# Value tiles and the second half of the keys projected during the first DRAM round trip

### What does this kernel compute?

```python
def reference(x, ctx_768, g_xattn, g_ffn, ...):   # x: 1 x 2048 x 256, ctx: 1 x 1601 x 192, 16 heads of 16
    q = layernorm(x) @ Wq.T + bq
    k = ctx @ Wk.T + bk
    v = ctx @ Wv.T + bv
    attn = softmax(einsum('bihd,bjhd->bhij', q, k) * SCALE)
    x = x + tanh(g_xattn) * (einsum('bhij,bjhd->bihd', attn, v) @ Wo.T + bo)
    # then a gated feed-forward, 256 -> 704 -> 256, on rounded activations and weights
    x = x + tanh(g_ffn) * ffn(layernorm(x))
    return x
```

### Which lines change?

START is put in another order: all 13 value tiles, the query tile of the other half and the four key tiles of the other half follow on the first 7 tiles, where the warming matmuls were. Only the 12 tiles of query blocks 1 to 3 are left between the chunks. The chunks of group 1 are split: 6 follow on those of group 0, the other 6 stand between the first score matmuls (`qk`). SyncE stores parts 5 to 13, brings in the first maxima, loads groups 2 and 3 as soon as parts 5 to 9 are in DRAM, and stores the parts 14 and 15 (queries of block 3) behind these loads.

```diff
-WARM, WARM_LOAD, WARM_X, WARM_H = 14, 54, 44, 48
+WARM, WARM_X, WARM_H = 14, 44, 48
...
-        LATER = [("q", 1, 0)] + [("k", 1, c) for c in range(4)]
+        START += [("v", kt, 0) for kt in range(KT)]
+        START += [("q", 1, 0)] + [("k", 1, c) for c in range(4)]
+        WAITING = len(START)
         for n in range(1, NB):
-            LATER += [("t", 0, n), ("t", 1, n), ("q", 0, n), ("q", 1, n)]
-        VALUES = [("v", kt, 0) for kt in range(KT)]
-        START += LATER + VALUES
+            START += [("t", 0, n), ("t", 1, n), ("q", 0, n), ("q", 1, n)]
         SB = 4
         HOST = 5
+        READY1, STORED = 10, 14
+        ALONE = 6
...
-            for i in range(HOST, len(PARTED)):
+            for i in range(HOST, STORED):
                 parts_to_dram(i)
             shift(0, 0)
-            all_in_dram(len(PARTED))
+            all_in_dram(READY1, HOST)
             for g in (2, 3):
                 load_q(0, g)
                 load_k(g)
+            for i in range(STORED, len(PARTED)):
+                parts_to_dram(i)
+            all_in_dram(len(PARTED))
...
-                if i == FIRST:
+                if i == FIRST + 7:
                     for n in range(1, 4):
                         sqrt_var(n)
...
-            keep_warm(WARM_LOAD, 7)
+            for i in range(FIRST, WAITING):
+                start_tile(i)
...
-            for chunks, tiles, at0 in (([(0, 0, c) for c in range(NCH)], LATER, FIRST),
-                                       ([(0, 1, c) for c in range(EARLY)], VALUES, FIRST + len(LATER))):
-                for k, chunk in enumerate(chunks):
-                    max_chunk(*chunk)
-                    for i in range(len(tiles) * k // len(chunks), len(tiles) * (k + 1) // len(chunks)):
-                        start_tile(at0 + i)
+            chunks = [(0, 0, c) for c in range(NCH)] + [(0, 1, c) for c in range(ALONE)]
+            count = len(START) - WAITING
+            for k, chunk in enumerate(chunks):
+                max_chunk(*chunk)
+                for i in range(count * k // len(chunks), count * (k + 1) // len(chunks)):
+                    start_tile(WAITING + i)
             pe.wait_ge(evac, len(START))
             pe.wait_ge(consts, 10)
-            for kt in range(LAG):
-                step(0, 0, kt, None, [])
+            for c in range(ALONE, EARLY):
+                max_chunk(0, 1, c)
+                for i in range(GH * LAG * (c - ALONE) // (EARLY - ALONE), GH * LAG * (c + 1 - ALONE) // (EARLY - ALONE)):
+                    qk(0, 0, i // GH, i % GH)
```

### What did one profiled run look like?

How to read it: one execution, slowest core, us unless ns; L and a number is a source line. 1 busy time by engine, 2 the same in 40 slices (tenths; PEclk the granted TensorE clock), 3 DMA queues, 4 the chain that set the end, 5 groups by cost and what they waited for, 6 DMA issues and landing times.

```text
span 724.2 us, 14754 instructions
## 1 busy us (share of the span) xinstructions
PE 686.3 (95%) x5988; PEld 313.1 (43%) x5988; DVE 615.3 (85%) x784; ACT 532.8 (74%) x971; POOL 132.9 (18%) x121
## 2 busy tenths in 40 slices
PE   5958999999999999999999999999999999998985
PEld 4824453443434343443434343434434344557473
DVE  5658677899999999999999999998999985668868
ACT  1414337888888888888888888888888876655962
POOL 9913373000000000000000000000000031301825
PEclk7979998999999999999999999999999999999999
DMA  9694359101010101101010101011000001000003
GB/s 257 165 139 153 108 130 148 40 11 25 10 33 10 25 12 31 32 8 32 13 26 9 32 11 24 18 25 32 10 11 10 4 10 49 9 2 1 0 2 117
DMA packets 27262, 32.33 MB, mean 45 GB/s; under 512 B 11997, under 2 KB 18910, under 8 KB 27194
## 3 DMA queue, kind: packets, MB, share of 16 engines
q1 hardware_dynamic: 26122, 29.02, 17.6%
q0 software_dynamic: 560, 2.16, 1.2%
q10 hardware_dynamic: 512, 0.20, 0.2%
HBM read 20.37 MB, written 10.08 MB: 42 GB/s over the span
## 4 chain that ended last, share of the span: by engine, by line
PE 83%; DVE 6%; ACT 5%; DMA 3%; issue 2%; SPq 0%; POOL 0%; DVEq 0%; ACTq 0%
PE PS L764 33%; PE PS L752 25%; PE PS L738 14%; PE PS L704 3%; PE PS L822 2%; DVE mx L982 1%; DMA KS<-k_scr 1%; PE PS L717 1%; ACT U L595 1%; ACT probs L606 1%; PE PS L710 1%; ACT V L654 1%; DVE xn L939 1%; PE PS L690 1%; PE PS L711 1%
## 5 line engine op out<-in xcount | busy, mean ns | idle before, releaser
L606 ACT ACTIVATE probs<-PS 128x512 f32<-128x512 f32 (+1 forms) x832 | 447.6, 596 | 79.1 <-PE PS L752 66.3
L982 DVE TENSOR_REDUCE mx<-PS 128x2 f32<-128x1024 f32 x384 | 460.7, 1220 | 40.6 <-PE PS L738 37.2
L764 PE MATMUL PS<-probs,V 128*32 128x256 f32 (+1 forms) x3328 | 263.6, 392 | 0.0
L752 PE MATMUL PS<-QS,KS 64*128 64x512 f32 (+1 forms) x832 | 219.9, 493 | 6.7 <-ACT probs L606 6.2
L738 PE MATMUL PS<-KS,QS 62*128 62x512 f32 (+1 forms) x1024 | 180.0, 368 | 11.0 <-DMA KS<-k_scr 7.5
L752 PEld LDWEIGHTS PS<-QS,KS 64*128 64x128 f32 (+1 forms) x832 | 83.8, 179 | 181.8 <-ACT probs L606 160.9
L764 PEld LDWEIGHTS PS<-probs,V 128*32 128x32 f32 (+1 forms) x3328 | 67.3, 108 | 134.9 <-ACT probs L606 113.1
L738 PEld LDWEIGHTS PS<-KS,QS 62*128 62x128 f32 x1024 | 96.0, 189 | 26.9 <-DVE mx L982 10.5
L516 POOL TENSOR_TENSOR big<-U,R 128x512 f32<-128x512 f32 x15 | 19.2, 1280 | 468.0 <-DMA R<-r_scr 468.0
L717 PE MATMUL PS<-ident 128*128 128x128 f32 x320 | 38.7, 285 | 1.8 <-POOL ident L444 1.8
L717 PEld LDWEIGHTS PS<-ident 128*128 128x128 f32 x320 | 38.4, 201 | 2.6 <-POOL ident L444 1.8
(11 more groups left out here) (148 smaller groups left out, 388.3 us busy)
## 6 DMA issues: line engine op xcount, KB each, us to landing
KS<-k_scr SPq DMA_DIRECT2D x24, 200.1 KB, 10.9
q_scr<-probs SPq DMA_DIRECT2D x16, 256.0 KB
QS<-q_scr SPq DMA_DIRECT2D x32, 128.0 KB, 3.0
k_scr<-probs SPq DMA_DIRECT2D x6, 400.0 KB
x_sb<-in_x SPq DMA_DIRECT2D x4, 512.0 KB, 10.6
QS<-q_scr SPq DMA_DIRECT2D x32, 64.0 KB, 2.3
out<-xn SPq DMA_DIRECT2D x16, 128.0 KB, 1.8
R<-r_scr SPq DMA_DIRECT2D x60, 32.0 KB, 1.8
```

Of the source, the lines that this page charges most:

```text
L606: act.activation(probs[0:r, (KT * g + kt) % PRING, j, :], PS[0:r, (GH * q + j) % SCR, :], ACT.Exp, scale=SCALE).then_inc(exp_done, 1)
L752: pe.matmul(PS[0:r, i % SCR, :], KR[r0:r0 + HALF, PAIRS * g + p, P * kt:P * kt + r], QR[r0:r0 + HALF, g, p, :], start=True, stop=True).the ...
L764: mm = pe.matmul(PS[32 * j:32 * j + 32, SCR, c0:c0 + QB // 2], V[0:r, kt, GH * g + j, :], probs[0:r, (KT * g + kt) % PRING, j, c0:c0 + QB ...
L982: dve.tensor_reduce(top[:, p, :, t], PS[:, bank:bank + 2, :], AX.X, ALU.max).then_inc(mx_reduced, 1)
```

### How long did it take before?

| What | Value |
|---|---|
| median of 3 runs | 731.51 us |
| the profiled execution, its span | 726.04 us, 724.2 us |
| TensorE busy, share of the span | 686.3 us, 95% |
| TensorE busy from 200 to 300 us | 98.91 of 100 us |
| VectorE busy; one maximum over 128x1024 | 615.3 us, 85%; 1220 ns |
| warming matmuls after the first 7 tiles | from 24.99 us, 12.22 us |
| TensorE idle ahead of the first maximum | 7.48 us, ended by the DMA of the first keys |
| a key tile (two pairs of matmuls), a query tile | 0.87 + 0.67 us, 1.91 us |
| the last of the 26 first reductions ends | 85.46 us |

### What was predicted before the run?

The first exponential was taken to set the end, since TensorE is busy 98.9% of the time from there on. It would come 16 us later, near 122, behind the last stores: 731.5 + 16 gives 747 us, range 737 to 754.

### Faster or slower?

New time over old: 1.0283, so slower.

The changed kernel takes 749.57 us in the median of 4 runs (748.18 to 750.24), against 730.7 us of the kernel before in the same job: a recorded ratio of 1.0283, 95% interval 1.0242 to 1.0324 (the recorded ratios are not the quotients of the medians; here that is 1.0258). The profiled execution has a span of 748.3 us, 24.1 more than the 724.2 of before. That is more than the medians are apart (18.9), since the kernel before scatters: 19 later runs of it lie between 722.65 and 733.64 us, median 727.37 (the slowest counts as slow and is left out of the ratios), and its profiled one (726.04) is in the lower half.

A forecast was written before the change was run, and what follows sets the result against it.

The forecast's parts named there:

- value, key and query tiles would fill the stretch before the first keys land: From 25 us on: 13 value tiles of 1.06 us, four key tiles of 1.54, a query tile of 1.91; 22 us, ending near 47.
- the first maxima would be reduced near 83 us: After the early tiles, 26 first maxima take 32 us at VectorE's pace plus about 4 at query tiles: 83, against 85.5 before.
- the last stores would land about 3 us behind the loads: Loads of groups 2 and 3 land near 119; the four stores behind them in SyncE's queue land about 3 us later.
- the first exponential come near 122, 16 us late: ScalarE's first exponential, waiting for every stored part, comes near 122, 16 us later; TensorE sits still at a maximum meanwhile.
- the maxima's way through DRAM: SyncE's storing and returning of the first maxima, after their reduction near 83, is done near 95.
- from the first issue to the end of the loads: Loads of groups 2 and 3, issued once the maxima's shift is done near 95, land near 119.
- they wait because they stand behind the loads in the same queue: SyncE issues the last two parts' stores after the loads of groups 2 and 3, so the stores land behind them.
- all this adds up to 747: Whole kernel: 731.5 plus the 16 us by which the first exponential is late gives 747; slower had chance 0.85.
- the early tiles would let the exponentials start some 10 us earlier if nothing else were in the way: Ahead of the steady part: with the first maxima near 83 and no wait for stores, exponentials could start some 10 us earlier.

### Why was the prediction right in the time, and where its steps were off?

The main cause of the measured outcome: the stores of the last two query parts, which ScalarE waits for before its first exponential, are issued behind 3 MB of loads for the later head groups, about 2 MB of which have still to move by then, and 0.7 MB of feed-forward weights come in beside them. They land 26.8 us after the last part is cut, where they take 5.0 us if they are issued ahead of the loads; with that order alone put right the kernel took 733.4 us instead of 749.6. The first exponential sets the end: 617.8 us of span follow it in the kernel before and 618.1 in the changed one. The smaller cause is of the same form: a store that frees a slot is issued behind the second group's key loads, and with that order alone put right the kernel took 740.2 us.

- That value, key and query tiles would fill the stretch before the first keys land. Right, and cheaper than forecast: not 22 us but 18 (26.29 to about 44.7), since a value tile took 0.87 us in a row of its own kind, not the 1.06 that it took between maxima, and a key tile 1.34, not 1.54. They end before the keys land. The first maximum starts 1.4 us later than before (46.05 against 44.69), but 1.1 us of that was there when the first seven tiles ended (26.29 against 25.17), ahead of the tiles that moved.
- That the first maxima would be reduced near 83 us. Wrong: they were at 91.0. The step took the pace of VectorE's reductions and a stall at each query tile, and left out that ScalarE's copies need free slots. The store that frees the slot of the last key part was issued behind 1.2 MB of key loads and took 17.3 us; ScalarE stood 15.0 us, TensorE 7.2 us, and the clock granted to TensorE fell to 0.61 on average from 45 to 65 us. With those stores ahead of the loads the kernel took 740.2 us, and the first maxima were in at 80.4 (at 85.2 in the profile of the kernel with both orders put right), on either side of the 83.
- That the last stores would land about 3 us behind the loads, and the first exponential come near 122, 16 us late. The mechanism was right, the size was not: it came at 130.2, 23.8 us late. From the reduced first maxima to the first exponential it was 39 us, as forecast (91.0 to 130.2; 83 to 122), but by errors that cancel: the maxima's way through DRAM took 6.5 us, not 12; from the first issue to the end of the loads it was 26.9, not 24; and the stores landed 5.6 us behind the loads, not 3. What is left, 8 us, is as much as the maxima were late. TensorE did stand still, though at a product for the scores, whose buffer the exponentials have to free, and not at a maximum.
- That they wait because they stand behind the loads in the same queue. So it was in the changed kernel, whose stores move once the key loads have ended, but it is not what makes them late. Issued on ScalarE's own queue at 103 to 106 us, before the last loads were issued, they moved between the loads' packets, yet landed no earlier, and the first exponential came at 131.2. What counts is whether they are issued before the bulk of the loads or after, not the queue.
- That all this adds up to 747. The time was met at 749.6 although the first exponential came 8 us later than forecast, and that is luck in part: the sum began at 731.5, the median of three runs. 19 later runs of the kernel before have a median of 727.4, and from that one the loss is 22.2 us, not 16; by the spans of the two profiled executions it is 24.1.
- That the early tiles would let the exponentials start some 10 us earlier if nothing else were in the way. Not borne out: with both groups of stores ahead of the loads the first exponential came 2.6 us earlier than before in the one profile (that of its slowest run), and the time, 724.0 us in the median, can't be told from that of the kernel before (ratio 0.9966, interval 0.9927 to 1.0005). By the chain the limit had moved to the query tiles of the last block, which now come after the first maxima, and to the feed-forward weights that VectorE reduces between the maxima, with the lower clock behind that. What each costs was not tested by itself.

### What carries over to other kernels?

Before a load is moved ahead of a store, ask who waits for the store: an engine may need it to reuse a buffer, and not for the data. A small transfer that something waits for has to be issued before the bulk ones; another queue did not save it here, where the engines were full. And where one moment separates a relay of waits from a steady part, compare that moment and the time behind it in both traces: here it accounted for the result of the change within 0.3 us. It is a check and no law: with the stores ahead of the loads the time behind that moment grew by 4 to 5 us.

### What did the hardware show that was not expected?

A store of 1 MB on a queue of its own, with 3 MB of loads in flight on another, moved 0.01 MB in the 4 us from 107 to 111 and took 25 us from its last issue to the first exponential, hardly other than on the loads' own queue; issued ahead of the loads it is in 5.0 us after the last part is cut. The second queue's share stays small while all have work (10.8% of the engines' time, beside 37.8% for the key loads and 49.0% for the weights, from 115 to 119 us), and the packets' sizes fit that: not far from equal numbers of packets from 115 to 127 us (134, 158 and 155), at 0.20, 0.59 and 0.42 us each. Why its first packet starts only at 110.7 us, 7.7 us after the first issue, stays open.
